# Per-head query features on half the rows of the array, and an output bias added in four parts, in a graph network kernel

**Trace summary.** One profiled execution on the slowest core, in us unless ns is written; L12 is line 12 of the kernel. 1 busy time (PEld: TensorE's weight loads), 2 busy tenths in 40 slices (PEclk: granted clock), 3 DMA queues, 4 the chain that ended last, 5 costly groups with the idle time before them and its releaser, 6 DMA issues.

```text
span 1785.5 us, 20316 instructions
## 1 busy us (share of the span) xinstructions
PE 1651.2 (92%) x7927; PEld 1309.8 (73%) x7927; DVE 1081.7 (61%) x1817; ACT 725.4 (41%) x966; POOL 973.9 (55%) x528
## 2 busy tenths in 40 slices
PE   6999998999899989999997999999999489999987
PEld 6776677788776657888866787877877478887863
DVE  7689877999887887443275434333342566432385
ACT  4536544332554644332312656565555221211112
POOL 4348422467778887775504767666666542324212
PEclk9999999999999998999998999999999799999998
DMA  9762121554432222432416877777775502122001
GB/s 336 182 164 25 1 65 34 130 118 95 87 62 24 1 1 48 95 48 48 158 49 225 297 251 257 262 243 268 253 248 185 175 6 71 47 71 69 2 1 47
DMA packets 146511, 212.07 MB, mean 119 GB/s; under 512 B 43725, under 2 KB 60337, under 8 KB 145169
## 3 DMA queue, kind: packets, MB, share of 16 engines
q1 hardware_dynamic: 98464, 176.96, 30.6%
q0 software_dynamic: 42832, 18.84, 8.6%
q10 hardware_dynamic: 5120, 14.99, 2.5%
HBM read 186.69 MB, written 30.08 MB: 121 GB/s over the span
## 4 chain that ended last, share of the span: by engine, by line
PE 64%; DVE 14%; POOL 10%; DMA 5%; issue 5%; ACT 3%; SPq 0%; DVEq 0%; POOLq 0%
PE PS L674 19%; PE PS L676 18%; PE PS L675 18%; POOL table_w L2472 4%; POOL table_c L2472 4%; PE PS L870 2%; DMA table_w<-edge_add,edge_ix 2%; DMA key_dram<-edge_f 1%; POOL W L2396 1%; PE PS L717 1%; DVE rden L1892 1%; POOL slots_x L2510 1%; DVE h_op L2118 1%; ACT W L1504 1%; PE PS L831 1%
## 5 line engine op out<-in xcount | busy, mean ns | idle before, releaser
L2396 POOL TENSOR_TENSOR W<-raw,W 128x2048 fp32r<-128x2048 f32 x34 | 161.4, 4750 | 290.2 <-ACT W L1250 290.2
L2472 POOL DMA_INDIRECT table_w<-edge_add,edge_ix x128 | 211.0, 1648 | 103.6 <-DMA table_w<-edge_add,edge_ix 70.4
L2472 POOL DMA_INDIRECT table_c<-edge_add,edge_ix x128 | 206.2, 1611 | 65.3 <-issue 35.4
L674 PE MATMUL PS<-op_b,W 128*128 128x512 f32 x576 | 227.2, 394 | 5.9 <-issue 3.3
L675 PE MATMUL PS<-op_b,W 128*128 128x512 f32 x576 | 225.2, 391 | 0.0
L676 PE MATMUL PS<-op_b,W 128*128 128x512 f32 x576 | 225.2, 391 | 0.0
L674 PE MATMUL PS<-W,op_a 128*128 128x512 f32 x480 | 189.7, 395 | 14.5 <-POOL W L2396 6.1
L676 PE MATMUL PS<-W,op_a 128*128 128x512 f32 x480 | 188.3, 392 | 0.0
L675 PE MATMUL PS<-W,op_a 128*128 128x512 f32 x480 | 188.2, 392 | 0.0
L2515 POOL TENSOR_TENSOR W<-raw,W 128x2048 fp32r<-128x2048 f32 x30 | 143.4, 4794 | 44.3 <-ACT W L1504 44.3
L1250 ACT ACTIVATE W<-raw 128x2048 fp32r<-128x2048 f32 x40 | 77.0, 1928 | 169.8 <-PE PS L676 123.2
(11 more groups left out here) (435 smaller groups left out, 3813.8 us busy)
## 6 DMA issues: line engine op xcount, KB each, us to landing
raw<-in_L_ffn_w_dram SPq DMA_DIRECT2D x46, 1024.0 KB, 6.0
raw_e<-in_L_ffn_w_dram SPq DMA_DIRECT2D x22, 1024.0 KB, 6.1
raw_v<-in_L_ffn_w_dram SPq DMA_DIRECT2D x22, 1024.0 KB, 5.3
raw<-in_L_mix_W_dram SPq DMA_DIRECT2D x16, 1024.0 KB, 5.4
raw<-table_c SPq DMA_DIRECT2D x10, 1024.0 KB, 5.2
key_row<-key_dram SPq DMA_DIRECT2D x32, 256.0 KB, 4.0
w_row<-in_edge_weight_dram SPq DMA_DIRECT2D x32, 256.0 KB, 5.4
table_w<-zero POOLq DMA_DIRECT2D x4, 1024.0 KB, 10.7
```

The lines of the kernel that those rows point to most:

```text
L674: pe.matmul(ps, lhs_hi, rhs_hi, start=start, stop=False)
L2396: pool.tensor_tensor(lo_at, raw[:, r % 2, :], hi_at.bitcast(F32), ALU.subtract).then_inc(lo_done, 1)
L2472: pool.indirect_dma_start(out=tb, out_offset=bass.IndirectOffsetOnAxis(ap=edge_ix[:, i, c:c + 1].bitcast(U32), axis=0), in_=edge_add[:, i, ...
```

**Timings so far.**

| what | value |
|---|---|
| median of 3 runs | 1779.61 us (1778.69 to 1790.4) |
| profiled execution: time, span | 1787.2 us, 1785.5 us |
| TensorE (PE) busy | 1651.2 us, 92% of the span |
| VectorE (DVE) busy | 1081.7 us, 61% |
| ScalarE (ACT) busy | 725.4 us, 41% |
| GpSimd (POOL) busy | 973.9 us, 55% |
| mean granted clock of TensorE | 0.971 of full speed |
| query products (L858), 128 instructions | median 592 ns each |

**Task.**

```python
def softmax_kernel(data, proj, is_query, eps=0.0001):
    d = data.shape[-1]
    normalizer = d ** (-0.25)
    ratio = proj.shape[0] ** (-0.5)
    data_dash = jnp.einsum('bhnd,md->bhnm', data * normalizer, proj)
    diag = jnp.sum(data ** 2, axis=-1, keepdims=True) * 0.5 * normalizer ** 2
    if is_query:
        m = jnp.max(data_dash, axis=-1, keepdims=True)
    else:
        m = jnp.max(data_dash, axis=(-2, -1), keepdims=True)
    return ratio * (jnp.exp(data_dash - diag - m) + eps)

for i in range(DEPTH):                       # DEPTH = 2
    y = layernorm(x, ln1_g[i], ln1_b[i])
    ...                                      # q, k, v: [1, 8 heads, 1024, 64]
    qp = softmax_kernel(q, proj[i], True)
    kp = softmax_kernel(k, proj[i], False)
    k_sum = kp.sum(axis=2)
    d_inv = 1.0 / jnp.einsum('bhnm,bhm->bhn', qp, k_sum)
    ctx = jnp.einsum('bhnm,bhnd->bhmd', kp, v)
    o = jnp.einsum('bhmd,bhnm,bhn->bhnd', ctx, qp, d_inv)
    o = o.transpose(0, 2, 1, 3).reshape(B, N, INNER)
    x = x + o @ Wo[i] + bo[i]
    ...                                      # layernorm and MLP
```

**Modification.**

`proj` holds each head's features once (64 rows for head 0, the same in the other 64 rows for head 1) and no zeros, so it is no longer cleared at the start, and ScalarE fills it in one instruction in place of two. Two token tiles are worked on together: for each tile two matmuls over 64 rows each, one on the upper and one on the lower half of the rows, write into two banks. A bank then holds one head for two token tiles, in place of two heads for one. The maxima and the exponentials are taken by bank as before, with the indices changed. The eight additions of `bo` to `X` are spread, two in each pair.

```diff
--- before.py
+++ after.py
@@ -341,7 +341,7 @@
         d_rows = place("d_rows", [P, N], F32, at_e)
         v_sum = place("v_sum", [P, D], F32, at_e + 4096)
         proj_nat = place("proj_nat", [P, 2, 2, DH])
-        proj = place("proj", [P, 2, NBF])
+        proj = place("proj", [P, NBF])
         rowv = place("rowv", [P, 3, D])
         colv = place("colv", [P, DEPTH, 40])
         stats = place("stats", [P, 4, 6])
@@ -852,14 +852,19 @@
                 for hp in range(HEADS // 2):
                     s = f"{l}.{hp}"
                     more = hp + 1 < HEADS // 2
-                    for t in range(NT):
-                        n = JOB_AT["qd" + s, t]
-                        open_job(n)
-                        pe.matmul(bank(n), q_T[:, hp, t * P:(t + 1) * P], proj[:, :, :].rearrange("p a m -> p (a m)"),
-                                  start=True, stop=True).then_inc(job_full, 1)
-                        if hp == 0 and t == 1:
+                    for t in range(0, NT, 2):
+                        n = [JOB_AT["qd" + s, t + h] for h in range(2)]
+                        for h in range(2):
+                            open_job(n[h])
+                        for i in range(2):
+                            for h in range(2):
+                                mm = pe.matmul(bank(n[h])[:, i * NBF:(i + 1) * NBF], q_T[h * DH:(h + 1) * DH, hp, (t + i) * P:(t + i + 1) * P],
+                                               proj[h * DH:(h + 1) * DH, :], start=True, stop=True)
+                                if i:
+                                    mm.then_inc(job_full, 1)
+                        if hp == 0 and t == 0:
                             max_turn(0)
-                        if hp == 0 and t == 3:
+                        if hp == 0 and t == 2:
                             max_spread(0)
                     n = JOB["ctx" + s]
                     open_job(n)
@@ -873,7 +878,7 @@
                     mm.then_inc(job_full, 1)
                     for t in range(NT):
                         n = JOB_AT["eT" + s, t]
-                        evacuated("qd" + s, t + 1)
+                        evacuated("qd" + s, t // 2 * 2 + 2)
                         open_job(n)
                         for q in range(4):
                             mm = pe.transpose(bank(n)[:, q * P:(q + 1) * P], G[:, t, q * P:(q + 1) * P], ident[:, :])
@@ -1301,8 +1306,7 @@
 
                 n = JOB[f"proj{l}"]
                 act.wait_ge(job_full, n + 1)
-                act.activation(proj[0:DH, 0, :], bank(n)[0:DH, 0:NBF], ACT.Copy, scale=NORMALIZER)
-                act.activation(proj[DH:P, 1, :], bank(n)[DH:P, 0:NBF], ACT.Copy, scale=NORMALIZER)
+                act.activation(proj[:, :], bank(n)[:, 0:NBF], ACT.Copy, scale=NORMALIZER)
                 act.activation(proj_k[:, 0, :], bank(n)[:, 0:NBF], ACT.Copy, scale=NORMALIZER).then_inc(job_act, 1)
 
             ln_gb = lambda l, first: (colv[:, l, first:first + 4], colv[:, l, first + 4:first + 8])
@@ -1396,8 +1400,10 @@
 
                     n = JOB_AT[f"qd{l}.{hp}", t]
                     act.wait_ge(qbias_ready, NT * (4 * l + hp) + t + 1)
-                    for h in range(2):
-                        ins = act.activation(G[:, t, h * NBF:(h + 1) * NBF], bank(n)[:, h * NBF:(h + 1) * NBF], ACT.Exp, bias=nqmax[:, t, h:h + 1])
+                    h = t % 2
+                    for i in range(2):
+                        at = t - h + i
+                        ins = act.activation(G[:, at, h * NBF:(h + 1) * NBF], bank(n)[:, i * NBF:(i + 1) * NBF], ACT.Exp, bias=nqmax[:, at, h:h + 1])
                     ins.then_inc(job_act, 1)
 
                 for t in range(NT):
@@ -1851,9 +1857,10 @@
                     for t in range(NT):
                         n = JOB_AT["qd" + s, t]
                         dve.wait_ge(job_full, n + 1)
-                        link(dve.tensor_reduce(nqmax[:, t, :], bank(n).rearrange("p (h m) -> p h m", h=2), AX_X, ALU.max,
+                        h, two = t % 2, slice(t - t % 2, t - t % 2 + 2)
+                        link(dve.tensor_reduce(nqmax[:, two, h], bank(n).rearrange("p (i m) -> p i m", i=2), AX_X, ALU.max,
                                                negate=True))
-                        dve.tensor_tensor(nqmax[:, t, :], nqmax[:, t, :], dexp[:, 0, t, 2 * hp:2 * hp + 2], ALU.add).then_inc(qbias_ready, 1)
+                        dve.tensor_tensor(nqmax[:, two, h], nqmax[:, two, h], dexp[:, 0, two, 2 * hp + h], ALU.add).then_inc(qbias_ready, 1)
                         if hp == 0 and t == 1:
                             max_diag(0)
                         if hp == 0 and t == 3:
@@ -1861,11 +1868,11 @@
                     if hp:
                         for c in range(2):
                             o_to_lo(hp - 1, c)
-                    if hp == 1:
+                    if hp == 0:
                         row_wait(f"bo{l}")
-                        for t in range(NT):
-                            ins = dve.tensor_tensor(X[:, t, :], X[:, t, :], rowv[:, row_at[f"bo{l}"] % 3, :], ALU.add)
-                        link(ins)
+                    for t in (2 * hp, 2 * hp + 1):
+                        ins = dve.tensor_tensor(X[:, t, :], X[:, t, :], rowv[:, row_at[f"bo{l}"] % 3, :], ALU.add)
+                    link(ins)
 
                     n = JOB["ctx" + s]
                     dve.wait_ge(job_full, n + 1)
@@ -2419,7 +2426,6 @@
                                compare_op=ALU.is_gt, fill=0.0, base=0, pattern=[[1, EXPERTS + 1], [-1, EXPERTS]], channel_multiplier=0)
             pool.affine_select(out=upper[:, :], in_=ones[:, :], compare_op=ALU.is_gt, fill=0.0, base=0,
                                pattern=[[1, P]], channel_multiplier=-1)
-            link(pool.memset(proj[:, :, :], 0.0))
             link(pool.memset(zero[:, :], 0.0))
 
             pool.affine_select(out=order[:, :], in_=ones[:, :], compare_op=ALU.is_ge, fill=2.0 * P, base=0,
```

**Effect.** New time over old: 1.0298, so slower.

The changed kernel takes 1836.06 us, the median of 4 runs (1829.38 to 1836.94), against 1781.78 us before. The ratio is 1.0298, with a 95% interval of 1.0269 to 1.0326: slower by 3%, some 54 us. The time lies outside the range of the prediction.

The account below looks back on a forecast made before the run. Key exponentials on ScalarE, then GpSimd's scatter in the second depth, were taken to bound the kernel. About 1 us of gains, set against possible clock losses, made no change likeliest: 1780 us predicted, range 1772 to 1791.

Parts of the forecast that it names:

- The query products take half the time: TensorE's query products in attention: a pair's sixteen take about 3.7 us in place of 7.4, if both row halves work together.
- What opens the context product is the key exponential: Pairs 1 to 3, first depth: ScalarE's key exponentials open the context product; TensorE waits some 3.5 us longer, no gain.
- A fall of the clock costs about 2 us each time: New TensorE idle time ahead of context products: three first-depth pairs would lose 6 us; two chances in five.
- strongest way to the slower side: Clock drop ahead of every context product, half speed throughout: three pairs lose 7 us each, about 1800 us; slower chance 0.06.
- Pair 0 gains half a microsecond: First depth's pair 0: query products end about 142.3 us, first key exponential about 141.8, so the gain ends at about 0.5 us.
- In the second depth what TensorE does is lost behind GpSimd's scatter of the graph's edges: Second depth: the chain lies in GpSimd's edge scatter up to its weight split at 693.63 us, so TensorE's saving is lost.
- The additions of the bias move in VectorE's idle time: The additions of bo, spread over the pairs, were to move within VectorE's idle time.

**Why the prediction was wrong.**

The main cause is the clock of TensorE. The change halves the query products, but TensorE has nothing to put in their place: it must wait for the key exponentials on ScalarE, 3.2 us in place of 0.4 in six of the eight head pairs. Late in that wait the granted clock falls from 2.4 to 1.2 GHz (from 1.00 to 0.50 of full speed), and the 64 short matmuls of the context product that follow run at the low level from the first to the last. In the first pair of each depth, pair 0, it falls ahead of its last 64-row products. So the context product takes 13.9 us in place of 7.3 in all eight pairs. Eight times 6.6 us is 53 us; the kernel went from 1781.78 to 1836.06 us, a loss of 54 us. That the two agree so closely is in part luck: each pair loses a little more, and some of the second depth's loss is absorbed, both told below. Two experiments carry the cause. With the 64-row products issued twice, which fills the wait, the kernel took 1783.8 us; with full-row products cut to half their columns, which opens the same wait with no 64-row product at all, it took 1824.5 us. And with long products set between the wait and the context products these took 7.25 us in all eight pairs.

- **The query products take half the time: right.** The sum had 3.7 us a pair in place of 7.4; in the six pairs other than pair 0 they take two stretches of 2.00 us in place of 7.13. The Trainium skill says under "Why this matters for your kernels" in "TensorE: Matmul & The Clock Gate" that matmuls over few rows run at the same time when each has its own group of rows; the trace agrees, at 4.0 us to 7.1.
- **What opens the context product is the key exponential, so a shorter query product only lengthens TensorE's wait: right.** That wait grew from 0.4 to 3.2 us; a growth of some 3.5 us was forecast.
- **A fall of the clock costs about 2 us each time, in three pairs, with two chances in five: wrong, and the step that failed.** The size was taken from one place in the trace before, where after a wait the clock was 0.64 for 4.2 us (which is a loss of 1.5 us rather than 2). What followed the wait there were key products of 256 columns, and they brought the clock back. The context products of 65 columns did not in 13.9 us, though they kept TensorE busy throughout, so the loss was not 2 us but all of the 6.6 us by which they are slower at half clock, and it came in eight pairs, not three. The prediction's strongest way to the slower side had this very case, half speed through the whole context product, but held it for unlikely (0.06 for slower by over 1%) and counted three pairs, so that it came to 1800 us.
- **Pair 0 gains half a microsecond: wrong.** It was left out of the sum of losses because its wait ahead of the context product was not expected to grow. But there the shorter products left two waits between themselves, of 1.50 and 0.70 us in the first depth, where the kernel before had one of 0.36; the clock was down between 137 and 138 us (0.54), and this pair's context product took 13.92 us too.
- **In the second depth what TensorE does is lost behind GpSimd's scatter of the graph's edges: wrong in size.** The chain of waits did run through GpSimd there, but the room was only what TensorE waited at the end of it: 6.1 us for a weight split and 3.3 us of issue. The second depth's attention began 29 us late and ended 58 us late (its last context product ended at 711.6 us in place of 653.1). After the change those two waits are down to 0.5 us, the low clock behind them is gone too (0.91 over 28 us before, 1.00 over 12 us of the like work after), and a later job, the choice of the experts, came 46 us late. So about 12 of the second depth's 29 us were absorbed, and GpSimd's share of the chain fell from 10% to 2%. That a chain runs elsewhere says nothing of how far off the next one is; the wait where they meet does.
- **The additions of the bias move in VectorE's idle time: right.** With them alone the kernel took 1780.8 us, ratio 0.9991 (0.9964 to 1.0018).

Per pair the loss is a little above the 6.6 us of the context product, since the first transposes and key products behind it also run at half clock: 1.06 us for the first four transposes, 0.60 later. The first depth's last context product ended 29.1 us later in all, 7.3 a pair; eight pairs make 58 us, and less the 12 us absorbed 46. The two traced executions differ by 48.5 us (1834.0 to 1785.5 us), the medians by 54. The Trainium skill, in "Part 1: The HAM clock gate" of "TensorE: Matmul & The Clock Gate", puts the penalty of the ramp to the full clock at under 1% of a typical kernel's span, for modelling. Here the loss is 3%, since the clock falls anew in each of eight pairs and is not got back within the slow work.

What stays open is when the low clock comes back and when it falls, and so why the 64 context matmuls did not bring it back in 13.9 us. In pair 0 of the changed kernel, in both depths, 64-row products at 0.50 did not bring it back, while full-row products of half the columns in the same places did. The number of rows alone does not decide it: in the kernel with the long products added, 64-row products of one pair 0 ran at 0.50 for about 3.5 us, and the clock was at 1.00 when the long products behind them began. In these three cases where it came back it had fallen within about 0.2 us of the products' start, and in the other two about 1 us before; whether that is the reason was not tried. Nor is it settled why the clock outlives some waits: with the long products added, four waits of 3.2 us passed with the clock at 1.00 and two did not.

**What to carry to other kernels.**

Before making an engine faster that is not what its successor waits for, look at what it will do with the time. Here an added wait of 3 us ahead of TensorE's short matmuls cost more than twice its own length, 6.6 us, since the clock fell and the short matmuls did not raise it. Take the price of a lost clock from the work that stands behind the wait, in full: here all 64 matmuls ran at half speed. Where the products can be shortened only into a wait, leave them, or move work of TensorE into the gap (here only needless work was put there: 1783.8 us in place of 1836.1).

**What the runs showed of the hardware.**

- A clock at the low level stayed there through 64 context matmuls of 65 columns, 13.9 us with TensorE busy from end to end, while in the kernel before the same matmuls ran at 1.00 from end to end in 7.3 us. These matmuls keep whichever level they begin with, in every pair of the kernels before and after. In the kernel with half the columns four pairs began at 1.00, fell within about 1 us, and stayed at 0.50 (12.93 to 13.62 us).
- The clock came back in long products: a burst of four float32 products of 512 columns, begun at 0.50, took 6.67 us and ended with the clock at 1.00, against 3.67 us for the same burst at full clock.
- The clock does not fall when the wait begins. In pair 1 of the changed kernel it was 1.00 over the first two microseconds of the wait and at 0.50 when the context products began.
- It came back at the end of 64-row products too: in pair 0 of the second depth of the kernel with the burst they ran at 0.50 for about 3.5 us, and the burst behind them ran at 1.00 (3.70 us). In the changed kernel such products ran at 0.50 for 3.8 us, and the context products behind them at 0.50.
